# Second feed-forward product by one level of Strassen for 14 of 16 token tiles

## The edit

For the last 14 token tiles the second product is made per pair of tiles ("quad"), as a 2 x 2 block product by one level of Strassen. The feature blocks are split in even (j = 0) and odd (j = 1) halves, the output in its two cuts, and the tiles are the two rows, so seven products of 16 matmuls stand for eight. The sums and differences of the halves of `w2q` are made once by VectorE, elementwise on the byte matrix (`bs`, and in place in `w2h`); those of `h` are made by VectorE in bfloat16 for each pair (`as_`, and in place in `h`). Four banks take the seven products: m3, m4 and m7 add onto m5, m2 and m1, which VectorE has first read into the running results. Tiles 0 and 1 are made directly. The buffers for x and the branch's result become four slots, reused in turn, the result is stored from `yr`, and the split last cut goes. Gelu writes block 0 of `h` in another order. The diff, cut to its core:

```diff
-LAST_CUTS = [slice(0, 512), slice(512, 768), slice(768, 1024)]
+PRODUCTS = ["m1", "m5", "m2", "m6", "m3", "m4", "m7"]
+NQ = M // 2
+QUADS = list(range(1, NQ))
...
+    slot_at = [a_R, a_XT + 24576, a_H0 + 16384, a_H0 + 24576]
+    xr = [at(f"xr{i}", D, F32, slot_at[i]) for i in range(4)]
+    yr = [at(f"yr{i}", D, F32, slot_at[i] + 4096) for i in range(4)]
+    bo_bc = at("bo_bc", D, F32, a_MB)
+    b2_bc = at("b2_bc", D, F32, a_R)
+    bs = [at("bs0", 16 * 512, FP8, a_XT + 16384), at("bs1", 16 * 512, FP8, a_XT),
+          at("bs2", 16 * 512, FP8, a_XT + 8192)]
+    as_ = [at(f"as{i}", 16 * 128, BF16, a_H0 + 4096 * i) for i in range(3)]
+    w2h = w2q8.ap().rearrange("p (i j n d) -> p j n i d", i=16, j=2, n=2, d=512)
+    h0t = h[0].ap().rearrange("p (k i j t) -> p k j i t", k=4, i=16, j=2, t=128)
+    def h_block(e, f):
+        b, tk = e // 4, e % 4
+        if b == 0:
+            return h[0][:, tk * 4096 + f * 128:tk * 4096 + (f + 1) * 128]
+        return h[b][:, f * BT + tk * 128:f * BT + (tk + 1) * 128]
+    def h_half(e, j):
+        b, tk = e // 4, e % 4
+        if b == 0:
+            return h0t[:, tk, j, :, :]
+        return h[b].ap().rearrange("p (i j k t) -> p k j i t", i=16, j=2, k=4, t=128)[:, tk, j, :, :]
+    def halves_of(t_, width):
+        return t_.ap().rearrange("p (i d) -> p i d", d=width)
+    def slot_of(e):
+        return e if e < 2 else (e - 2) % 4
+    def slot_use(e):
+        return sum(1 for q in range(e + 1) if slot_of(q) == slot_of(e))
...
+    def quad_banks(q):
+        t0, t1 = (pW, pX) if q % 2 == 1 else (pQ, pY)
+        return {"a": t0[:, 0:512], "b": t0[:, 512:1024],
+                "c": t1[:, 0:512], "d": t1[:, 512:1024]}
+    def products_done(q, name):
+        return 4 + 7 * (q - 1) + PRODUCTS.index(name) + 1
...
-                sy.wait_ge(s_mm1, 3 * NF)
+                sy.wait_ge(s_q2, NP)
...
                 def load_xy(e):
                     sl = slice(e * 128, (e + 1) * 128)
...
+                    i = slot_of(e)
+                    sy.dma_start(xr[i][:, :], x_in.ap()[sl, :]).then_inc(d_xy[i], 16)
+                    sy.dma_start(yr[i][:, :], scr_yw.ap()[sl, :]).then_inc(d_xy[i], 16)
+                def store(e):
+                    i = slot_of(e)
+                    sy.dma_start(out_t.ap()[e * 128:(e + 1) * 128, :],
+                                 yr[i][:, :]).then_inc(d_out[i], 16)
+                def wait_store(e):
+                    sy.wait_ge(d_out[slot_of(e)], 16 * slot_use(e))
+                sy.wait_ge(s_bias, 1)
                 load_xy(0)
+                sy.wait_ge(s_mm1, NB * NF)
                 load_xy(1)
...
+                for e in range(2):
+                    sy.wait_ge(s_ep, 2 * e + 2)
+                    store(e)
+                    wait_store(e)
+                    load_xy(e + 2)
+                for q in QUADS[:-1]:
+                    sy.wait_ge(s_ep, 4 * q + 3)
+                    store(2 * q + 1)
+                    if q == 1:
+                        sy.wait_ge(s_mm2, products_done(1, "m7"))
+                        load_xy(4)
+                        load_xy(5)
+                    sy.wait_ge(s_ep, 4 * q + 4)
+                    store(2 * q)
+                    if q + 2 < NQ:
+                        wait_store(2 * q + 1)
+                        load_xy(2 * q + 5)
+                        wait_store(2 * q)
+                        load_xy(2 * q + 4)
+                sl = slice((M - 2) * 128, (M - 1) * 128)
+                i = slot_of(M - 2)
+                sy.wait_ge(s_ep, 4 * NQ - 3)
+                sy.dma_start(out_t.ap()[sl, 512:1024], yr[i][:, 512:1024]).then_inc(d_out[i], 16)
+                sy.wait_ge(s_ep, 4 * NQ - 1)
+                store(M - 1)
+                sy.wait_ge(s_ep, 4 * NQ)
...
+                    if b == 0:
+                        dst = h0t[:, :, f % 2, f // 2, :]
+                        src = pA[n % 8].rearrange("p (k t) -> p k t", k=4)
...
+                def b_sum(dst, in0, in1, op, part, parts):
+                    c = 16 // parts
+                    cs = slice(part * c, (part + 1) * c)
+                    return dv.tensor_tensor(dst[:, cs, :], in0[:, cs, :], in1[:, cs, :], op, saturate=False)
+                bs3 = [halves_of(bs[i], 512) for i in range(3)]
+                as3 = [halves_of(as_[i], 128) for i in range(3)]
+                def prep(e):
+                    i = slot_of(e)
+                    dv.wait_ge(d_xy[i], 32 * slot_use(e))
                     dv.scalar_tensor_tensor(xr[i][:, :], xr[i][:, :], sa[:, e:e + 1],
                                             yr[i][:, :], ALU.mult, ALU.add)
                     dv.drain()
                     dv.scalar_tensor_tensor(xr[i][:, :], bo_bc[:, :], sb[:, e:e + 1],
                                             xr[i][:, :], ALU.add, ALU.add)
                     dv.drain()
...
+                def direct_out(e, n, done):
+                    i = slot_of(e)
+                    cs = CUTS[n]
+                    dv.wait_ge(s_mm2, done)
+                    dv.tensor_tensor(yr[i][:, cs], ptile[e][:, cs], xr[i][:, cs],
+                                     ALU.add).then_inc(s_ep, 1)
+                def a_sums_12(q):
+                    dv.tensor_tensor(as3[0], h_half(2 * q, 0), h_half(2 * q + 1, 1),
+                                     ALU.add).then_inc(s_as, 1)
+                    dv.tensor_tensor(as3[1], h_half(2 * q, 0), h_half(2 * q, 1),
+                                     ALU.add).then_inc(s_as, 1)
+                def a_sums_rest(q):
+                    dv.tensor_tensor(as3[2], h_half(2 * q + 1, 0), h_half(2 * q + 1, 1),
+                                     ALU.add).then_inc(s_as, 1)
+                    dv.tensor_tensor(h_half(2 * q + 1, 0), h_half(2 * q + 1, 0),
+                                     h_half(2 * q, 0), ALU.subtract).then_inc(s_as, 1)
+                    dv.tensor_tensor(h_half(2 * q, 1), h_half(2 * q, 1),
+                                     h_half(2 * q + 1, 1), ALU.subtract).then_inc(s_as, 1)
+                def quad(q):
+                    i1, i2 = slot_of(2 * q), slot_of(2 * q + 1)
+                    lo, hi = CUTS
+                    bank = quad_banks(q)
+                    x11, x12 = xr[i1][:, lo], xr[i1][:, hi]
+                    x21, x22 = xr[i2][:, lo], xr[i2][:, hi]
+                    dv.wait_ge(s_mm2, products_done(q, "m5"))
+                    dv.tensor_tensor(x11, x11, bank["a"], ALU.subtract)
+                    dv.tensor_tensor(x22, x22, bank["a"], ALU.subtract).then_inc(s_part, 1)
+                    dv.drain()
+                    dv.tensor_tensor(x22, x22, bank["c"], ALU.add).then_inc(s_part, 1)
+                    if q == 1:
+                        b_sum(w2h[:, 1, 0, :, :], w2h[:, 1, 0, :, :], w2h[:, 0, 0, :, :],
+                              ALU.subtract, 1, 2).then_inc(s_bs, 1)
+                    dv.wait_ge(s_mm2, products_done(q, "m2"))
+                    dv.tensor_tensor(x11, x11, bank["b"], ALU.subtract)
+                    dv.drain()
+                    dv.tensor_tensor(x22, x22, bank["b"], ALU.subtract).then_inc(s_part, 1)
+                    if q + 1 < NQ:
+                        a_sums_12(q + 1)
+                        a_sums_rest(q + 1)
+                    dv.drain()
+                    dv.wait_ge(s_mm2, products_done(q, "m3"))
+                    dv.tensor_tensor(yr[i1][:, hi], x12, bank["a"], ALU.add).then_inc(s_ep, 1)
+                    dv.tensor_tensor(x22, x22, bank["a"], ALU.add)
+                    dv.drain()
+                    dv.tensor_tensor(yr[i2][:, hi], x22, bank["d"], ALU.add).then_inc(s_ep, 1)
+                    if 1 < q < NQ - 1:
+                        prep(2 * q + 2)
+                        prep(2 * q + 3)
+                    dv.wait_ge(s_mm2, products_done(q, "m4"))
+                    dv.tensor_tensor(yr[i2][:, lo], x21, bank["b"], ALU.add).then_inc(s_ep, 1)
+                    dv.tensor_tensor(x11, x11, bank["b"], ALU.add)
+                    dv.drain()
+                    dv.wait_ge(s_mm2, products_done(q, "m7"))
+                    dv.tensor_tensor(yr[i1][:, lo], x11, bank["c"], ALU.add).then_inc(s_ep, 1)
+                    if q == 1:
+                        prep(4)
+                        prep(5)
+                dv.drain()
+                dv.wait_ge(s_mm1, 3 * NF)
+                b_sum(bs3[0], w2h[:, 0, 0, :, :], w2h[:, 1, 1, :, :], ALU.add, 0,
+                      1).then_inc(s_bs, 1)
+                dv.wait_ge(d_bias, 32)
+                dv.tensor_tensor(bo_bc[:, :], bo_bc[:, :], b2_bc[:, :], ALU.add).then_inc(s_bias, 1)
+                b_sum(bs3[1], w2h[:, 0, 0, :, :], w2h[:, 0, 1, :, :], ALU.add, 0,
+                      1).then_inc(s_bs, 1)
+                b_sum(bs3[2], w2h[:, 1, 0, :, :], w2h[:, 1, 1, :, :], ALU.add, 0,
+                      1).then_inc(s_bs, 1)
+                prep(0)
+                direct_out(0, 0, 1)
+                prep(1)
+                direct_out(0, 1, 2)
```

(97 more changed lines are left out.)

## What the kernel has to compute

```python
xn = _layernorm(x)
x = x + ssm_branch(xn) + _L0_ffn_ref(xn, W1, b1, W2, b2)

def _ternary(w):
    scale = max(mean(abs(w)), 1e-8)
    return clip(round(w / scale), -1.0, 1.0)          # forward value

def _L0_ffn_ref(x, W1, b1, W2, b2):                   # per core 2048 tokens, 1024 wide
    h = gelu(einsum('bsd,fd->bsf', x, _ternary(W1)) + b1)   # 4096 features
    return einsum('bsf,df->bsd', h, _ternary(W2)) + b2
```

## The kernel as it stood

| | before |
|---|---|
| time, median of 3 runs | 595.06 us (594.85 to 595.08) |
| profiled execution, span of the slowest core | 594.4 us (cores 592.2 to 594.4) |
| TensorE busy (matmul) | 574.9 us, 97% |
| VectorE busy | 268.3 us, 45% |
| ScalarE busy | 232.5 us, 39% |
| chain of waits, share of TensorE | 87% |

### Its profile

The page is one execution under the profiler, slowest core; times in us unless marked ns, Lnnn a source line. Parts: engine busy times, 40 slices in busy tenths (PEclk is TensorE's granted clock), DMA queues, the critical chain, the costliest instruction groups (busy, mean ns, idle before and its releaser), DMA issues.

```text
span 594.4 us, 9011 instructions; the slowest of 8 cores (592.2 to 594.4 us)
## 1 busy us (share of the span) xinstructions
PE 574.9 (97%) x3450; PEld 292.2 (49%) x3450; DVE 268.3 (45%) x437; ACT 232.5 (39%) x301; POOL 18.8 (3%) x34
## 2 busy tenths in 40 slices
PE   5788999999999999999999999999999999999998
PEld 1465677775444444444444444444444444444445
DVE  6778888864999200000098971132222222222332
ACT  3677999986443777775434434000000000000000
POOL 5100000001000000000000000000000000000000
PEclk9698999999999999999999999999999999999999
DMA  7999999678687455560119973033333333333331
GB/s 184 206 274 297 301 284 298 254 242 321 217 311 256 158 203 207 212 213 0 19 57 283 295 219 125 9 133 119 130 137 112 107 106 108 108 106 107 106 110 68
DMA packets 21769, 104.02 MB, mean 175 GB/s; under 512 B 2998, under 2 KB 3382, under 8 KB 14816
## 3 DMA queue, kind: packets, MB, share of 16 engines
q1 hardware_dynamic: 18148, 92.10, 48.1%
q0 software_dynamic: 3280, 11.27, 6.3%
q10 hardware_dynamic: 300, 0.09, 0.1%
HBM read 89.04 MB, written 16.78 MB: 178 GB/s over the span
## 4 chain that ended last, share of the span: by engine, by line
PE 87%; DMA 8%; issue 2%; ACT 1%; DVE 1%; DVEq 0%; SPq 0%; POOL 0%; ACTq 0%; POOLq 0%
PE pQ L1038 10%; PE pQ L1019 9%; PE pY L1038 9%; PE pY L1019 9%; PE pW L1038 9%; PE pX L1019 9%; PE pW L1019 9%; PE pX L1038 9%; PE pW L925 7%; PE pY L901 4%; DMA rwC<-w 2%; DMA woT<-wo 2%; DMA scr_yw<-yws 2%; DMA gx<-x 1%; PE pX L870 1%
## 5 line engine op out<-in xcount | busy, mean ns | idle before, releaser
L1038 PE MATMUL pQ<-w2q,h 128*128 128x512 fp8e4 (+1 forms) x288 | 59.6, 367 | 0.0
L1019 PE MATMUL pQ<-xT,w1q 128*128 128x512 bf16 x256 | 57.9, 379 | 0.6 <-DVE w1q L800 0.6
L1019 PE MATMUL pY<-xT,w1q 128*128 128x512 bf16 x256 | 57.9, 379 | 0.0
L1019 PE MATMUL pW<-xT,w1q 128*128 128x512 bf16 x256 | 57.9, 379 | 0.0
L1019 PE MATMUL pX<-xT,w1q 128*128 128x512 bf16 x256 | 57.9, 379 | 0.0
L925 PE MATMUL pW<-woT,yT 128*128 128x512 bf16 x240 | 55.6, 386 | 0.3 <-ACT yws L548 0.3
L1038 PE MATMUL pY<-w2q,h 128*128 128x512 fp8e4 x256 | 55.9, 379 | 0.0
L1038 PE MATMUL pW<-w2q,h 128*128 128x512 fp8e4 x256 | 55.9, 379 | 0.0
L1038 PE MATMUL pX<-w2q,h 128*128 128x512 fp8e4 (+1 forms) x256 | 52.5, 366 | 0.0
L719 DVE TENSOR_TENSOR u<-xn,gm 128x1024 bf16<-128x1024 bf16 x80 | 49.5, 684 | 0.2 <-ACT xn L499 0.2
L1038 PEld LDWEIGHTS pQ<-w2q,h 128*128 128x128 bf16 x288 | 28.1, 98 | 30.6
(11 more groups left out here) (132 smaller groups left out, 585.5 us busy)
## 6 DMA issues: line engine op xcount, KB each, us to landing
kr<-w SPq DMA_DIRECT2D x20, 1024.0 KB, 5.2
p<-w SPq DMA_DIRECT2D x13, 1024.0 KB, 7.1
g<-w SPq DMA_DIRECT2D x9, 1024.0 KB, 8.9
gx<-x SPq DMA_DIRECT2D x16, 512.0 KB, 7.5
scr_yw<-yws POOLq DMA_DIRECT2D x16, 512.0 KB, 8.0
xr<-x SPq DMA_DIRECT2D x16, 512.0 KB, 4.9
yr<-scr_yw SPq DMA_DIRECT2D x16, 512.0 KB, 5.7
out<-osb SPq DMA_DIRECT2D x15, 512.0 KB, 3.0
```

The lines of the kernel that those rows point to most:

```text
L1019: inst = te.matmul(pA[n % 8], w1q8[:, f * 1024 + k * 128:f * 1024 + (k + 1) * 128], x3[:, k, :, :], start=(k == 0), stop=(k == 7))
L1038: inst = te.matmul(out_psum(e, n, cs), h[b][:, f * BT + tk * 128:f * BT + (tk + 1) * 128], w2q8[:, f * 1024 + cs.start:f * 1024 + cs.stop] ...
```

## Expected

The prediction took TensorE, running the second product without a gap, as the bound: 595.1 - 24.2 (removed matmuls) + 6 (first-pair waits) + 0.5 (wider last addition and store) = 577.4 us; predicted 577, range 571 to 583.

## Measured

The kernel now needs 1.6% less time.

| | before | after |
|---|---|---|
| time, median | 595.07 us | 585.9 us (585.78 to 586.08) |
| ratio, 95% interval | | 0.9844 (0.9832 to 0.9856) |
| profiled execution, span of the slowest core | 594.4 us | 583.9 us (cores 579.2 to 583.9) |
| TensorE busy | 574.9 us | 554.4 us |
| VectorE busy | 268.3 us | 382.9 us |

The account below looks back on a forecast made before the run.

Parts of the forecast that it names:

- the 24.2 us: Second product on TensorE: 784 matmuls replace 896; the 112 removed, all on the path, at 0.216 us each save 24.2 us.
- the wider last addition and store: End of the kernel: the last addition takes 0.69 for 0.42 us; with the store this adds 0.5 us.
- VectorE's late sums and subtractions: First pair: sums, prepared x and partial subtractions make the fifth and sixth product wait, 2 and 4 us.
- A byte sum: VectorE at the start: 8192 elements at the float addition's rate, 9 to 10 us each, about 48 us for five.
- The forecast's better case: Start of the second product: if byte sums run at the two-byte rate, the waits vanish and the time is 571.5 us.
- the step that failed: Steady-state pairs: VectorE's added work, with two sets of banks, is hidden beside TensorE; no wait was added for the second pair.
- one steady pair: VectorE per pair: PSUM additions 7.6, sums of h 6.8, passes over x 5.1, together 19.5 us beside 24.2 of TensorE.

## Review

### Why the prediction was wrong

**The outcome.** The change took 9.2 us off (595.07 to 585.9 us, ratio 0.9844, 0.9832 to 0.9856). The forecast was 577 us, range 571 to 583, with a chance of 0.95 that the gain would reach 2% and 0.01 that it would not; it was 1.6%. The direction and what is removed were right, the gain was half of the 18 us forecast.

**What bounds the stretch, and the 24.2 us.** Right. The forecast took 112 matmuls at 0.216 us off a TensorE that never waits. From the third pair of tiles on, a pair takes 24.2 us (first products at 459.62 and 483.80 us). With the in-place sums of the ternary matrix and the reloads of tiles 2 to 5 left out, the kernel took 571.8 us: 23.3 us of the 24.2 are there, and 0.5 of the rest is the wider last addition and store, as forecast. The last 0.4 was not traced.

**The main cause of the small gain** is two waits of TensorE, one in each of the first two pairs, with the lower clock behind them: 14.9 us together, about half of it each. The first comes from VectorE's late sums of the ternary matrix, the second from a reload that starts late. With both causes left out the kernel took 571.8 us. The forecast had the first in its sum and the second at nothing.

**The first pair, sized well, in part by luck.** The forecast allowed 6 us for VectorE's late sums and subtractions, 2 before the fifth product and 4 before the sixth, without a chain behind either number; measured are 7.2 (the pair takes 31.4 us), 4.0 of waiting before the fifth and 1.2 before the sixth, with 1.6 of slow matmuls between. Without the three in-place sums the kernel took 578.6 us, 7.3 less, and the pair 24.6 us. A byte sum was put at 9 to 10 us by the rate of a float addition and took 8.69. The Trainium skill ("VectorE: DVE Perf Modes", "What auto-detection actually checks") has the two-source add doubled only where every tensor is 16 bits wide, with a step of one; the trace agrees: 8192 bytes in 8.69 us are 0.94 elements a ns, 2048 bfloat16 in 1.22 us are 1.7. The forecast's better case, 571.5 us if byte sums ran at the two-byte rate, overlooked the second pair too: even without the three sums the second pair took 31.5 us on the core that ended last.

**The second pair, the step that failed.** The forecast priced one steady pair, 19.5 us of VectorE beside 24.2 us of TensorE, and took VectorE's work in every pair but the first as hidden. It had no term for a reload that can start only late. The second pair is not a steady one. Its slots for x lie on the part of `h` that the first pair reads to its last product, so the loads of tiles 4 and 5 cannot be issued before that; behind a store in SyncE's queue the last of them goes at 431.3 us, 3.6 after the next pair's start, and lands 11.2 us later; then VectorE still needs 2.6 us of passes and 1.3 us of subtractions before the fifth product. The sum had to be a chain: about 19 us (427.7 to 446.8) from the end of the first pair to a product that TensorE reaches after 14. In place of 0 stood 7.7 us: 5.1 of waiting and 2.4 at the lower clock, with 0.2 of rounding in the starts. With the loads of tiles 4 and 5 alone left out, the kernel took 579.3 us, 6.6 less, and the wait was gone, though VectorE had the same passes to make. 577.4 + 7.7 = 585.1, so this one term is nearly the whole miss.

**The clock.** The forecast had no term for it. After the 5.1 us wait the granted clock read 0.50 between 446.6 and 451 us, the 1.2 GHz level, and 32 matmuls took 9.50 us in place of 7.07. With 25 matmuls into an unread bank in that wait the granted clock stayed at 1.00 on all eight cores and the 32 took 7.07; from there to the end a core needed 134.6 us and not 137.1. The Trainium skill ("TensorE: Matmul & The Clock Gate", Part 1) gives 1.2 GHz as the array's clock in its idle state and 2.4 GHz in its busy one, and the 0.50 and 1.00 of these stretches agree. In the first pair the clock fell too and cost nothing: with that wait mostly filled, the next product still started at 420.86 us (420.83 without the filling), as VectorE's byte sum and subtractions set it. On the time of the chip the filling could not be resolved (585.35 and 585.58 us, with intervals that overlap that of the unfilled kernel): the 25 matmuls that kept the clock up also ran 0.8 us or more past the moment at which the product could have started.

**What stays open.** The landing time of the reload. With the loads of tiles 6 and 7 held back, the longest wait fell from 5.2 to 3.9 us, and the time (585.36 us) could not be told from the changed kernel's. How the rest divides between the transfers' size and eight cores doing it at once was not tried. Nor was an order in which the loads of tiles 4 and 5 stand before the store of tile 3, which held them back by about 1.6 us, or a layout in which their slots lie elsewhere; the kernel leaves 768 bytes a partition of SBUF unused, and a slot takes 8192.

### What to carry to other kernels

Price the hand-over, not only the steady state: for each of the first rounds, write down which buffer it borrows, who reads that last, and the whole chain from there (issue, landing, passes) against the time at which the bound engine arrives. Two waits, 5 us of them behind a reload that could start only when the previous round had finished reading, took 15 of 24 us. A wait of TensorE can also cost clock behind it: here it cost 2.4 us where TensorE itself set the next start, and nothing where VectorE did.

### What the runs showed of the hardware

- After waits of TensorE of 2.0 to 3.3 us the granted clock was halved on some cores and not on others: the changed kernel's cores 2 and 5 waited 2.79 and 2.76 us and then took 7.07 and 8.53 us for the same 32 matmuls. The shortest wait with a halved clock behind it was 2.00 us (16 matmuls in 5.30 us, cores 0 and 7 of the run with 16 filling matmuls), the longest without 3.30 (core 1 of the run without the in-place sums).
- The load of 0.5 MB that ended tile 5's reload landed 11.2 us after issue, while the core moved 2.7 MB (239 GB/s), against 5.7 us in the median of the sixteen such loads of that core.
- Cores that do the same work ended 4.7 us apart (579.2 to 583.9 us), in the kernel before 2.2: each one's wait for the reload differed (2.5 to 5.2 us), with the clock behind it the second pair took 27.1 to 31.9 us, and the metric takes the longest.
